# Attention: row maxima turned and fetched first in a slot, three copies on ScalarE, two third parts on GpSimd

### What is the reference?

```
x = layer_norm(H)                           # 512 x 64
q, k, v = x Wq + bq, x Wk + bk, x Wv + bv   # q scaled by 8 ** -0.5
s[h, t, u] = q[h, t] . k[h, u] + bias[h, u] # bias from the edges
p = softmax(s, over u)
H = H + (p v) Wo + bo
```

### What was edited?

The turning of the maxima of sequence k-1 moves from step 5 to step 1 of a slot, the turning of the input of k+1 from step 1 to step 3, its query and key matmul from step 3 to step 5; their splits move with them. The sync engine stores and fetches the maxima ahead of the query and key parts. Three copies out of `ps_m` (`xT`, `values`, `oT`) go from VectorE to ScalarE, and the two third parts from VectorE to GpSimd.

```diff
 # sync, slot
                 if live(i, k + 2):
                     fetch(i, k + 2)
+                if live(i, k - 1):
+                    m = (k - 1) % UNROLL
+                    wait(sp, pk_low, through(i, k - 1))
+                    sp.dma_start(peak_scr.rearrange("a (r p) -> r a p", p=P), peak_parts[:]).then_inc(peak_stored, 16)
+                    wait(sp, peak_stored, through(i, k - 1) * 16)
+                    sp.dma_start(qs[m][PEAK:STACK, :, :].rearrange("a h t -> a (h t)"), peak_scr).then_inc(peak_in[m], 16)
+                    sp.sem_inc(passed, 1)
                 if live(i, k + 1):
...
                 if live(i, k - 1):
                     m = (k - 1) % UNROLL
-                    wait(sp, pk_low, through(i, k - 1))
-                    sp.dma_start(peak_scr.rearrange("a (r p) -> r a p", p=P), peak_parts[:]).then_inc(peak_stored, 16)
-                    wait(sp, peak_stored, through(i, k - 1) * 16)
-                    sp.dma_start(qs[m][PEAK:STACK, :, :].rearrange("a h t -> a (h t)"), peak_scr).then_inc(peak_in[m], 16)
                     wait(sp, peak_in[m], (round_of(i, k - 1) + 1) * 16)
 # tensor, slot
-                    if step == 1 and live(i, k + 1):
+                    if step == 1 and live(i, k - 1):
+                        wait(pe, row_maxed, through(i, k - 1) * ROWS)
+                        wait(pe, v_copied, through(i, k))
+                        wait(pe, added, before(i, k - 3))
+                        pe.sem_inc(passed, 1)
+                        nc.tensor.transpose(ps_m[0:ROWS, 0:P], peaks[(k - 1) % UNROLL][:], w["ident"][:]).then_inc(pk_done, 1)
+                    if step == 3 and live(i, k + 1):
                         wait(pe, cur_in, through(i, k + 1) * 16)
+                        wait(pe, pk_rest, through(i, k - 1))
+                        wait(pe, v_copied, through(i, k))
...
-                    if step == 3 and live(i, k + 1):
+                    if step == 5 and live(i, k + 1):
                         wait(pe, x_copied, through(i, k + 1))
                         pe.sem_inc(passed, 1)
                         nc.tensor.matmul(ps_m[:], wqk[:], xT[:], start=True, stop=True).then_inc(qk_done, 1)
-                    if step == 5 and live(i, k - 1):
...
 # scalar, slot: ahead of the step's exponential
+                    if step == 2 and live(i, k - 1):
+                        ...   # peak_parts[:, 0] (was at step 6)
                     if step == 4 and live(i, k + 1):
+                        wait(act, turned, through(i, k + 1))
+                        wait(act, v_done, before(i, k + 1))
+                        nc.scalar.activation(xT[0:D, :], ps_m[0:D, :], ACT.Copy).then_inc(x_copied, 1)
+                    if step == 6 and live(i, k + 1):
                         ...   # parts[:, 0] (was at step 4)
+                    if step == 10 and live(i, k + 1):
+                        ...   # values, from ps_m (was VectorE)
+                    if step == 14 and live(i, k - 3):
+                        ...   # oT, from ps_m (was VectorE)
 # scalar, slot: behind the step's exponential
-                    if step == 5 and live(i, k + 1):
+                    if step == 3 and live(i, k - 1):
+                        ...   # peak_parts[:, 1] (was at step 7)
+                    if step == 7 and live(i, k + 1):
                         wait(act, qk_rest, through(i, k + 1))
                         nc.scalar.activation(parts[:, 1, :], rest[:], ACT.Copy).then_inc(qk_mid, 1)
-                    if step == 7 and live(i, k - 1):
...
+        @block.gpsimd
+        def _(pool):
+            def slot(i, k):
+                if live(i, k - 1):
+                    wait(pool, pk_mid, through(i, k - 1))
+                    nc.gpsimd.tensor_tensor(peak_parts[:, 2, :], peak_rest[:], peak_parts[:, 1, :],
+                                            ALU.subtract).then_inc(pk_low, 1)
+                if live(i, k + 1):
+                    wait(pool, qk_mid, through(i, k + 1))
+                    nc.gpsimd.tensor_tensor(parts[:, 2, :], rest[:], parts[:, 1, :], ALU.subtract).then_inc(qk_low, 1)
+
+            pipe.run(pool, slot)
 # vector, slot: the three copies and the two third parts go; peak_rest at step 2 (was 6), rest at step 6 (was 4)
```

More of the change, by code:

```diff
@@ L2118, in slot @@
                         nc.tensor.matmul(ps_m[:], wqk[:], xT[:], start=True, stop=True).then_inc(qk_done, 1)
-                    if step == 5 and live(i, k - 1):
-                        wait(pe, row_maxed, through(i, k - 1) * ROWS)
-                        wait(pe, added, before(i, k - 3))
+                    if step == 7 and live(i, k - 3):
                         wait(pe, qk_rest, through(i, k + 1))
-                        pe.sem_inc(passed, 1)
-                        nc.tensor.transpose(ps_m[0:ROWS, 0:P], peaks[(k - 1) % UNROLL][:], w["ident"][:]).then_inc(pk_done, 1)
-                    if step == 7 and live(i, k - 3):
                         wait(pe, pk_rest, through(i, k - 1))
@@ L2168, in slot @@
                 for step in range(STEPS):
+                    if step == 2 and live(i, k - 1):
+                        wait(act, pk_done, through(i, k - 1))
+                        wait(act, peak_stored, before(i, k - 1) * 16)
+                        nc.scalar.activation(peak_parts[:, 0, :], ps_m[0:ROWS, 0:P], ACT.Copy, scale=-1.0).then_inc(pk_high, 1)
                     if step == 4 and live(i, k + 1):
+                        wait(act, turned, through(i, k + 1))
+                        wait(act, v_done, before(i, k + 1))
+                        nc.scalar.activation(xT[0:D, :], ps_m[0:D, :], ACT.Copy).then_inc(x_copied, 1)
+                    if step == 6 and live(i, k + 1):
                         wait(act, qk_done, through(i, k + 1))
@@ L2172, in slot @@
                         nc.scalar.activation(parts[:, 0, :], ps_m[:], ACT.Copy).then_inc(qk_high, 1)
[L2173 to L2176, removed]
+                    if step == 10 and live(i, k + 1):
+                        wait(act, v_done, through(i, k + 1))
+                        wait(act, o_done, before(i, k - 2) * 2)
+                        nc.scalar.activation(values[(k + 1) % UNROLL][:, :, :, 0:HD],
+                                             ps_m[:, 0:C * D].rearrange("p (c h x) -> p c h x", c=C, x=HD),
+                                             ACT.Copy).then_inc(v_copied, 1)
+                    if step == 14 and live(i, k - 3):
+                        wait(act, n_turned, through(i, k - 3))
+                        wait(act, out_done, before(i, k - 3))
+                        nc.scalar.activation(oT[0:D, :], ps_m[0:D, :], ACT.Copy).then_inc(n_copied, 1)
                     if step == 7 and live(i, k - 3):
@@ L2187, in slot @@
                         nc.scalar.activation(probs[quad][:, h, c:c + 2, :], ps_col[n % 2][:], ACT.Exp).then_inc(powered, 1)
-                    if step == 5 and live(i, k + 1):
+                    if step == 3 and live(i, k - 1):
+                        wait(act, pk_rest, through(i, k - 1))
+                        nc.scalar.activation(peak_parts[:, 1, :], peak_rest[:], ACT.Copy).then_inc(pk_mid, 1)
+                    if step == 7 and live(i, k + 1):
                         wait(act, qk_rest, through(i, k + 1))
                         nc.scalar.activation(parts[:, 1, :], rest[:], ACT.Copy).then_inc(qk_mid, 1)
-                    if step == 7 and live(i, k - 1):
-                        wait(act, pk_rest, through(i, k - 1))
-                        nc.scalar.activation(peak_parts[:, 1, :], peak_rest[:], ACT.Copy).then_inc(pk_mid, 1)
             pipe.run(act, slot)
+        @block.gpsimd
[9 more added lines that the diff above has]
+            pipe.run(pool, slot)
         @block.vector
@@ L2239, in slot @@
                                                  ALU.subtract).then_inc(pk_rest, 1)
[L2240 to L2243, removed]
+                    if step == 6 and live(i, k + 1):
+                        wait(vec, qk_high, through(i, k + 1))
+                        wait(vec, qk_low, before(i, k + 1))
+                        vec.tensor_tensor(rest[:], ps_m[:], parts[:, 0, :], ALU.subtract).then_inc(qk_rest, 1)
                     if step == 8 and live(i, k - 3):
                         normalise(i, k - 3, 0)
[L2246 to L2251, removed]
                     if step == 12 and live(i, k - 3):
                         normalise(i, k - 3, 1)
[L2254 to L2257, removed]
             vec.tensor_scalar(wqk[:, 0:D], wqk[:, 0:D], HD ** -0.5, None, ALU.mult).then_inc(ready, 1)
```

### Where does the old version spend its time?

The page is one execution under the profiler, slowest core; times in us unless marked ns, Lnnn a source line. Parts: engine busy times, 40 slices in busy tenths (PEclk is TensorE's granted clock), DMA queues, the critical chain, the costliest instruction groups (busy, mean ns, idle before and its releaser), DMA issues. The chain is left out here.

```text
span 6258.0 us, 70757 instructions
## 1 busy us (share of the span) xinstructions
PE 4666.2 (75%) x16963; PEld 2065.6 (33%) x16963; DVE 4827.8 (77%) x4907; ACT 3976.3 (64%) x4557; POOL 3479.9 (56%) x1783
## 2 busy tenths in 40 slices
PE   8901646778877778877788877658946999999568
PEld 5600212233333333333333333343312333333423
DVE  6787659999999999999999999351236787775543
ACT  2212658888888888888888888234532565566334
POOL 4413449999999999999999999300010000000011
PEclk9999769999999999999999999859976999999589
DMA  3300553333333333233333232100002222221000
GB/s 64 57 31 37 194 190 107 111 115 104 111 102 113 115 112 104 100 113 113 114 104 116 98 112 99 57 0 4 0 27 68 66 73 64 69 69 36 0 14 16
DMA packets 196808, 500.15 MB, mean 80 GB/s; under 512 B 49847, under 2 KB 85840, under 8 KB 190872
## 3 DMA queue, kind: packets, MB, share of 16 engines
q1 hardware_dynamic: 185624, 482.07, 24.0%
q0 software_dynamic: 6272, 9.98, 1.3%
q10 hardware_dynamic: 4588, 4.59, 0.2%
HBM read 395.07 MB, written 101.47 MB: 79 GB/s over the span
## 5 line engine op out<-in xcount | busy, mean ns | idle before, releaser
L1214 POOL TENSOR_TENSOR scan_hg<-scan_h,scan_guard 128x1024 f32<-128x1024 f32 x768 | 1800.5, 2358 | 36.7 <-DVE scan_h L1295 6.6
L1295 DVE TENSOR_TENSOR_SCAN scan_h<-scan_decay,scan_ps_b 128x1024 f32<-128x1024 f32 x768 | 1751.6, 2281 | 25.9
L961 PE MATMUL scan_ps_y<-scan_ch,ident 128*128 128x512 f32 x3072 | 1508.0, 615 | 26.1 <-issue 14.3
L1221 POOL TENSOR_TENSOR scan_ch<-scan_hg,scan_c_rows 128x1024 f32<-128x1024 f32 x512 | 1207.6, 2359 | 0.0
L1188 ACT ACTIVATE scan_guard<-scan_after,scan_bias,scan_A 128x1024 f32<-128x1024 f32 x768 | 918.4, 1235 | 305.1 <-POOL scan_hg L1214 301.6
L931 PE MATMUL scan_ps_b<-scan_bc,scan_sel 96*128 96x512 bf16 x1536 | 475.9, 392 | 693.3 <-DVE scan_h L1295 626.5
L1289 DVE TENSOR_TENSOR scan_ps_b<-scan_du,scan_ps_b 128x1024 f32<-128x1024 f32 x768 | 926.3, 1206 | 7.5 <-PE scan_ps_b L931 5.0
L1182 ACT ACTIVATE scan_decay<-scan_delta,scan_A 128x1022 f32<-128x1022 f32 x768 | 829.2, 1138 | 81.3 <-DVE scan_h L1295 68.4
L2217 DVE TENSOR_REDUCE attn_peaks<-attn_ps_row 128x1 f32<-128x512 f32 x1024 | 656.6, 686 | 227.7 <-PE attn_ps_row L2062 210.5
L961 PEld LDWEIGHTS scan_ps_y<-scan_ch,ident 128*128 128x128 f32 x3072 | 603.0, 197 | 564.4 <-issue 462.9
L2187 ACT ACTIVATE attn_probs<-attn_ps_col 128x1024 f32<-128x1024 f32 x512 | 522.1, 1022 | 400.8 <-PE attn_ps_col L2072 400.7
(11 more groups left out here) (378 smaller groups left out, 6849.1 us busy)
## 6 DMA issues: line engine op xcount, KB each, us to landing
scan_c_rows<-scratch_c SPq DMA_DIRECT2D x512, 512.0 KB, 3.7
scratch_q<-attn_parts SPq DMA_DIRECT2D x96, 192.0 KB, 3.0
attn_qs<-scratch_q SPq DMA_DIRECT2D x32, 576.0 KB
attn_ks<-scratch_k SPq DMA_DIRECT2D x96, 192.0 KB
scratch_bc<-pre_parts SPq DMA_DIRECT2D x16, 576.0 KB
target<-in_L_attn_edge_index SPq DMA_DIRECT2D x32, 256.0 KB, 3.6
scratch_u<-pre_u SPq DMA_DIRECT2D x16, 512.0 KB, 2.7
scratch_gate<-pre_gate SPq DMA_DIRECT2D x16, 512.0 KB, 3.4
```

Source lines behind the costliest of these rows:

```text
L961: last = nc.tensor.matmul(ps_y[:, q, :], w["ident"][:], ch[n % LAG][:, q, :], start=n == 0, stop=n == DST - 1)
L1214: nc.gpsimd.tensor_tensor(hg_of(n)[:], h[n % H_RING][:], guard[n % RING][:], ALU.mult).then_inc(multiplied, 1)
L1221: nc.gpsimd.tensor_tensor(ch[n % LAG][:], hg_of(n)[:], c_rows[c_slot(n)][:], ALU.mult).then_inc(pool_weighted, 1)
L1295: vec.tensor_tensor_scan(h[n % H_RING][:].rearrange("p s t -> p (s t)"), decay[n % RING][:].rearrange("p s t -> p (s t)"), ps_b[n % 2][:]. ...
```

### How long did it take before?

| | us |
|---|---|
| median of 3 runs | 6262.62 (6255.85 to 6273.11) |
| the profiled execution | 6259.83 |
| its span in the trace | 6258.0 |
| first to last row score of attention (line 2062) | 4735.4 to 5736.1 |
| VectorE, row maxima (line 2217), 1024 of them | 656.6 busy, mean 686 ns |
| ScalarE, exponentials (line 2187), 512 of them | 522.1 busy, mean 1022 ns |
| TensorE idle before a column score, until the maxima were fetched | 43.5, 34 times |
| TensorE idle before a row score, until the keys were fetched | 33.7, 6 times |

### What happened to the run time?

Slower: a run takes 0.68% more time than it did.

The kernel after takes 6304.49 us (median of 6 runs, 6285.15 to 6327.88) against 6261.21 us before (6 runs, 6255.85 to 6273.11): ratio 1.0068, 95% interval 1.0044 to 1.0092. It is slower, by 43 us in the medians. The profiled execution is the fastest of the six, 6285.15 us, with a span of 6283.3 us, 25.3 us above the span before.

The account below looks back on a forecast made before the run. The prediction took attention to be bound by a loop through the DMA queue, from one query and key stack landing to the next; its terms summed to +0.8 us a slot, +22 us over some 28 slots: 6285 us, range 6235 to 6318.

Parts of the forecast that it names:

- +22 us: Whole kernel: +0.8 us a slot over some 28 full attention slots, giving 6285 us.
- The transfer of the maxima, 3.4 us: Head of an attention slot: the first column matmul's wait for the row maxima goes, -3.4 us a slot.
- The first row matmuls come behind the landing instead, 1.0 us: Head of an attention slot: the first two row matmuls now follow the query and key stack's landing, +1.0 us.
- Query and key two steps later, 3.5 us: Attention slot: the query and key middle part is copied two steps later, +3.5 us.
- GpSimd in place of VectorE for the third part, 0.5 us: Query and key third part in a slot: an estimated 1.2 us on GpSimd against VectorE's 0.68, +0.5 us.
- Less VectorE work returns 0.8 us: Attention slot: less VectorE work before step 7 returns about 0.8 us, an estimate.
- the sum of 0.8 us: One attention slot: -3.4 + 1.0 + 3.5 + 0.5 - 0.8 = +0.8 us.
- The rival named on the other side: Attention loop: steps so much faster that parts leave nearly on time, 2 us less a slot, about 6205 us; faster 0.25.

### Why the kernel became slower, and where the prediction held

The main cause: in attention a slot is the time from one landing of the query and key stack to the next, and the change took the maxima's transfer out of that loop only to delay the parts that feed it by more. The stretch from the landing to the store of the next parts went from 15.66 to 16.59 us, and the whole slot, both at full clock, from 29.89 to 30.67 us: 22 us over 28 slots, of the 25 us between the two profiled spans. With the same engines, but the query and key turned at their old, early step and the maxima's transfer sent between the store of the parts and their fetch, the kernel took 6187.52 us instead of 6304.49: 117 us hang on the order of steps and transfers, with what it does to the clock (1.00 there in this stage, 0.95 after the change). Most of the rest of the 43 us in the medians goes with TensorE's clock, of which most runs after were granted less.

The prediction, 6285 us in a range of 6235 to 6318, had the direction and the mechanism, and half of the size: +22 us where the medians show +43. Its terms for one slot:

- The transfer of the maxima, 3.4 us, leaves the head of the slot: it did, 3.37 us are gone.
- The first row matmuls come behind the landing instead, 1.0 us: it is 0.44 us at full clock. The prediction took a pair from a half-clock slot for the usual one.
- Query and key two steps later, 3.5 us: 10.75 to 14.26 us from column score to middle part, 3.51.
- GpSimd in place of VectorE for the third part, 0.5 us: 1162 ns against 681, and 0.35 us more from the middle part to the store. The Trainium skill (GPSIMD Engine Reference, section 4.1, Engine selection) puts GpSimd at about twice VectorE's time for elementwise work on two inputs; this trace shows 1.7 times.
- Less VectorE work returns 0.8 us, an estimate with no row behind it: this step failed, it returned nothing. With the copies and third parts moved off VectorE and the order left as it was, the stretch from column score to middle part took 10.74 us, before 10.75. With the new order and all that work still on VectorE, it took 14.70 us from the row score to the middle part, and with the whole change 14.70 as well; the full-clock slots, 30.46 and 30.67 us, differ by GpSimd's part. The lighter VectorE only waited more for row scores, 306.8 us in all where it was 210.5: in these steps TensorE sets the pace.

The misses nearly cancel, which is luck: the sum of 0.8 us measured +0.93 at full clock. By the mean gap from one store of the parts to the next, 31.46 and 32.27 us, it is 23 us over 28 slots, nearly all of the 25 us between the two profiled spans.

The term that is missing is the clock of the other runs. The profiled execution after is the fastest of six, at a granted clock of 0.912 over the whole span, the one before had 0.910, so this pair shows the loop and hardly the clock; the slowest after, 6327.88 us, had 0.903. At 0.912 the kernel after took 6285.15 us and the kernel before 6256.47 and 6260.59, some 27 us less; about 16 of the 43 us go with the clock. A prediction read off one trace took its clock as given.

In the profiled run after, the mean wait at the head of the slot was 2.2 us instead of 1.2, and 13 of 28 slots exceeded 32.5 us instead of 7: in such a slot the weighting matmuls took 1.94 us instead of 1.07, that is 1.2 in place of 2.4 GHz. But half clock cost the profiled run before as much, in more slots and less in each: the mean gap exceeds the slot at full clock by 1.57 us there and by 1.60 after. With eight matmuls without use in each of these waits the kernel after took 6276.11 us, 28 us less, at a granted clock of 0.912 to 0.915 and with the loop as long (30.65 us at full clock). Why five of six runs after were granted 0.909 or less, and 13 of 22 before 0.910 or more, is open. The Trainium skill (TensorE: Matmul & The Clock Gate, section Part 1: The HAM clock gate) says that activity releases a clock which is throttled by default. The kernel in which these waits are all but gone, at 1.00 in this stage, agrees with it; that 11 of 28 slots exceeded 32.5 us with the waits filled shows that the wait alone does not decide.

The change has two halves, and each alone costs about as much. The order of steps alone gave a ratio of 1.0029, the move of copies and third parts to ScalarE and GpSimd alone 1.0027; the product, 1.0056, lies in the interval of the whole, 1.0044 to 1.0092. The first is the loop: the full-clock slot grew by 0.57 us, 16 us over 28 slots, and so much the medians differ. For the second the prediction had a small gain, 0.5 us of cost against 0.8 of return. Alone it lengthens full-clock slots by 0.3 us: the store of the parts leaves 1.89 us behind the middle part instead of 1.54, while TensorE comes to its wait 18.09 us behind the middle part, before 18.08, so it stands longer there. In the profiled run, the slowest of seven, the mean wait was 1.7 us instead of 1.2, and 18 of 28 slots exceeded 32.5 us at a granted clock of 0.91 against 0.94. Why the clock fell in so many more of them no run isolates.

The rival named on the other side, that the faster steps let the parts leave at nearly their old time, did not come: the parts left 0.93 us later.

### What carries over to other kernels?

When a transfer is taken off a pipeline's loop, look at what closes the loop next, and count what the reordering does to that one: here the wait for the maxima could go for 79 us of gain, or for 43 us of loss, and the difference was two steps of the query and key, and the place of the maxima's transfer in the sync engine's order. Put the short transfer into a gap that the long one leaves anyway (here between the store of the parts and their fetch). And a wait of TensorE costs more than its length where the clock falls behind it, so a slot without any wait is worth more than the wait's own microseconds.

### What did the runs show of the hardware?

Half clock does not follow the length of the wait alone. In the kernel after, behind a wait of 2.61 us the matmuls started at full clock, which fell about 1 us later, for some 6 us; behind one of 2.01 us it did not fall at all. In the kernel before, a slot with a wait of 1.59 us began at half clock (a pair of bf16 matmuls in 1.03 us). A wait of 0.86 us there was followed by eight weighting matmuls in 1.07 us, at full clock, and the next, of 0.90 us, by a fall at once:

```profile
5169.90 0.60 PE L2072 MATMUL attn_ps_col<-attn_qs,attn_ks 78*128 78x512 bf16 x2 [0.90 <-DMA attn_qs<-scratch_peak]
...
5170.43 1.94 PE L2084 MATMUL attn_ps_o<-attn_probs,attn_values 128*32 128x512 f32 x8
```

Runs of the one kernel after lie 43 us apart, 6285 to 6328 us, and their order is that of the granted clock (0.912 to 0.903). The kernel whose waits for transfers are all but gone (2.5 us in 800) holds 1.00 in this stage, and its four runs lie within 13 us.
